# Units of row maxima placed by a table of work, 0 to 3 a step, with a fourth slot of stacks

### What is the reference?

```python
# layer 0 (causal), x is (2, 1024, 128), H = 16, dh = 8
q = x @ wq + x @ Aq @ Bq * LORA_SCALE; k = x @ wk; v = x @ wv + x @ Av @ Bv * LORA_SCALE
q, k = apply_rope(q), apply_rope(k)
scores = einsum('bhqd,bhkd->bhqk', q, k) / sqrt(dh)
attn = softmax(where(causal, -1e9, scores))
x = layernorm(x + einsum('bhqk,bhkd->bhqd', attn, v) @ wo)
# layer 1 (every query sees every key)
q, k, v = split((layernorm(x) * ln1_w + ln1_b) @ w_qkv)
y = x + (softmax(q @ k.T / sqrt(dh)) @ v) @ w_proj
# then a mixture of 8 experts, top 1, each 128 -> 512 -> 128 with gelu, and a last layernorm
```

### Which lines change?

The rule "two units a step, 13 steps ahead" goes. A table is made while the kernel is built: from the last step back, it places the last unit not yet placed at a step as long as VectorE's work there (units, joins, outputs, the closing of layer 0) stays below an amount that grows with TensorE's columns in the step, with up to 1,500 ns of difference carried to the step before, and at most three units a step. All units of a chunk lie at least 12,000 ns of the table's step lengths ahead of the chunk. A unit is also placed where the time since its group's stacks were loaded grows short. TensorE issues the first unit of a step ahead of the scores, the second between scores and values, and a third behind the values. The stacks get a fourth slot, so a fourth group is loaded at the start and each load may come a group earlier; the semaphores of the maxima rows are now one for each slot and chunk. To make room, the closing of layer 0 uses the buffers of the projection (`terms`, `rest`, `qk`) in place of its own, with eight tiles of `total` in place of sixteen. VectorE's `take_rest` goes ahead of the first unit of its step; it stood behind it.

```diff
-SLOTS = 3
-AHEAD = 5
+SLOTS = 4
...
-UPS = 2
-assert len(UNITS) == UPS * NS
+CHUNK_START = {(n, c): min(i for i, step in enumerate(STEPS) if step[:2] == (n, c)) for n in range(NG) for c in range(NCH)}
...
-LEAD = KB + AHEAD
-def unit_at(s, k):
-    u = UPS * (s + LEAD) + k
-    return u if u < len(UNITS) else None
...
-LOAD = {FIRST[n - 2] + 1: n for n in range(SLOTS, NG)}
...
+PE_STEP, PE_STEP_COLUMN, PE_UNIT, PE_UNIT_COLUMN = 300, 3.25, 15, 0.4
+DVE_UNIT, DVE_MASK, DVE_CHUNK, DVE_JOIN = 100, 100, 620, 450
+DVE_QUARTER = ((PRODUCT, 1950), (OUTER, 2300), (INNER, 1100), (REST_Q, 700), (REST_K, 700))
+WAY_OF_STACK = 8
+WAY_OF_MAXIMA = 12000
+MOST_UNITS = 3
+SHARE = (1.4, 1.1)
+SAVED = 1500
...
+def place_units():
+    steps, lasts, left, s, saved = {}, [], len(UNITS) - 1, NS - 1, 0
+    while left >= 0:
+        dve = DVE_CHUNK * (s in TURN_OUTPUTS) + sum(cost for at, cost in DVE_QUARTER if s in at)
+        share = SHARE[group_of(STEPS[max(s, 0)][0])[0]]
+        pe = share * (PE_STEP + PE_STEP_COLUMN * STEPS[s][4]) + saved if s >= 0 else 0
+        taken = []
+        while left >= 0 and len(taken) < MOST_UNITS:
+            n, pair, qb, ck, w, diag = UNITS[left]
+            start = CHUNK_START[n, qb // QPC]
+            if start <= s or sum(length for at, length in lasts if at < start) < WAY_OF_MAXIMA:
+                break
+            cost = 2 * (w + DVE_UNIT + DVE_MASK * diag) + DVE_JOIN * (left in LAST_UNIT.values())
+            more = share * (PE_UNIT + PE_UNIT_COLUMN * w)
+            of_group = left - min(i for i, unit in enumerate(UNITS) if unit[0] == n) + 1
+            urgent = n >= SLOTS and of_group > MOST_UNITS * (s - FIRST[n - SLOTS + 1] - WAY_OF_STACK)
+            if s >= 0 and dve + cost > pe + more and not urgent:
+                break
+            dve, pe = dve + cost, pe + more
+            taken.append(left)
+            left -= 1
+        steps[s] = taken[::-1]
+        lasts.append((s, max(dve, pe - saved, PE_STEP)))
+        saved = min(pe - dve, SAVED)
+        s -= 1
+    return steps
+
+UNITS_OF = place_units()
+LEAD = -min(UNITS_OF)
...
+LOAD = {}
+for n in range(SLOTS, NG):
+    free = max(FIRST[n - SLOTS + 1], STORED_AT.get(n, 0) + 2, *LOAD, 0)
+    LOAD[min(s for s in TURN_MAXIMA if s > free)] = n
...
         load(2)
+        load(3)
...
-                sp.wait_ge(st_ready, 2 * FIRST[n - 2])
+                sp.wait_ge(st_ready, 2 * FIRST[n - SLOTS + 1])
...
-            if unit_at(s, 0) is not None:
-                unit(unit_at(s, 0))
+            units = iter(UNITS_OF.get(s, []))
+            for u in itertools.islice(units, 1):
+                unit(u)
             if 0 <= s < NS:
...
                 scores(s, 0)
                 scores(s, 1)
-            if unit_at(s, 1) is not None:
-                unit(unit_at(s, 1))
+            for u in itertools.islice(units, 1):
+                unit(u)
             if 1 <= s <= NS:
                 values(s - 1)
+            for u in units:
+                unit(u)
...
-            for k in range(UPS):
-                if unit_at(s, k) is not None:
-                    unit(unit_at(s, k))
-                if (s, k) in JOIN_AT:
-                    join(*JOIN_AT[s, k])
-                if k == 0 and s in REST_Q:
-                    take_rest("q", *REST_Q[s])
-                if k == 0 and s in REST_K:
-                    take_rest("k", *REST_K[s])
+            if s in REST_Q:
+                take_rest("q", *REST_Q[s])
+            if s in REST_K:
+                take_rest("k", *REST_K[s])
+            for u in UNITS_OF.get(s, []):
+                unit(u)
+                if u in JOIN_AFTER:
+                    join(*JOIN_AFTER[u])
```

More of the change, by code:

```diff
@@ L1 @@
+import itertools
 from contextlib import ExitStack
@@ L83 @@
 NS = len(STEPS)
-UPS = 2
-assert len(UNITS) == UPS * NS
 FIRST = [min(i for i, step in enumerate(STEPS) if step[0] == n) for n in range(NG)] + [NS]
+CHUNK_START = {(n, c): min(i for i, step in enumerate(STEPS) if step[:2] == (n, c)) for n in range(NG) for c in range(NCH)}
 CHUNK_END = {(n, c): max(i for i, step in enumerate(STEPS) if step[:2] == (n, c)) for n in range(NG) for c in range(NCH)}
-LEAD = KB + AHEAD
-def unit_at(s, k):
-    u = UPS * (s + LEAD) + k
-    return u if u < len(UNITS) else None
[L97 to L100, removed]
 COPY_OUTPUTS = {e + 1: key for key, e in CHUNK_END.items()}
 TURN_OUTPUTS = {e + 2: key for key, e in CHUNK_END.items()}
-assert len(TURN_MAXIMA) == len(LAST_UNIT) and len(TURN_OUTPUTS) == len(CHUNK_END)
+assert len(TURN_OUTPUTS) == len(CHUNK_END)
 PREPARE = [FIRST[GROUPS * (b + 1)] + 3 for b in range(B)]
@@ L117 @@
 STORE = {PREPARE[b] + 16: b for b in range(B)}
-LOAD = {FIRST[n - 2] + 1: n for n in range(SLOTS, NG)}
 END = NS + 2
+PE_STEP, PE_STEP_COLUMN, PE_UNIT, PE_UNIT_COLUMN = 300, 3.25, 15, 0.4
[6 more added lines that the diff above has]
+SAVED = 1500
+LAST_UNIT = {(n, c): max(i for i, unit in enumerate(UNITS) if unit[0] == n and unit[2] // QPC == c)
+             for n in range(NG) for c in range(NCH)}
@@ new lines @@
+UNITS_OF = place_units()
+LEAD = -min(UNITS_OF)
+STEP_OF = {u: s for s, units in UNITS_OF.items() for u in units}
+JOIN_AFTER = {u: key for key, u in LAST_UNIT.items()}
+TURN_MAXIMA = {STEP_OF[u] + 1: key for key, u in LAST_UNIT.items()}
+STORED_AT = {LAYERS * GROUPS + GROUPS * b: s for s, b in STORE.items()}
+LOAD = {}
+for n in range(SLOTS, NG):
+    free = max(FIRST[n - SLOTS + 1], STORED_AT.get(n, 0) + 2, *LOAD, 0)
+    LOAD[min(s for s in TURN_MAXIMA if s > free)] = n
+assert len(TURN_MAXIMA) == len(LAST_UNIT)
@@ L122, in ring_order @@
+assert all(STEP_OF[u] > min(s for s, at in LOAD.items() if at == unit[0]) + 3
+           for u, unit in enumerate(UNITS) if unit[0] >= SLOTS)
 def ring_order():
@@ L125, in ring_order @@
     for s in range(-LEAD, END):
-        for k in range(UPS):
-            u = unit_at(s, k)
-            if u is not None:
-                order += [("unit", u, 0), ("unit", u, 1)]
+        for u in UNITS_OF.get(s, []):
+            order += [("unit", u, 0), ("unit", u, 1)]
         for what, at in (("maxima", TURN_MAXIMA), ("outputs", TURN_OUTPUTS), ("attn", TURN_ATTN),
@@ L343, in project @@
     bank, rot_bank = ([m["st"][:, CH * i:CH * i + CH] for i in k] for k in ((0, 2), (1, 3)))
-    straight, crossed, qk = sb("straight", [P, CH]), sb("crossed", [P, CH]), sb("qk", [P, 2, CH])
+    terms, qk = sb("terms", [P, 2, CH]), sb("qk", [P, 2, CH])
+    straight, crossed = terms[:, 0, :], terms[:, 1, :]
     parts = m["probs"][:].rearrange("p s j q -> p (s j q)").bitcast(BF16)[:, 0:2 * PARTS * B * T].rearrange(
@@ L404, in _ @@
                 dve.wait_ge(whole, n)
-            nc.vector.tensor_tensor(straight[:], bank[n % 2], w["cos"][:, tc], ALU.mult).then_inc(turned, 1)
-            nc.vector.tensor_tensor(crossed[:], rot_bank[n % 2], w["sin"][:, tc], ALU.mult).then_inc(turned, 1)
+            nc.vector.tensor_tensor(straight, bank[n % 2], w["cos"][:, tc], ALU.mult).then_inc(turned, 1)
+            nc.vector.tensor_tensor(crossed, rot_bank[n % 2], w["sin"][:, tc], ALU.mult).then_inc(turned, 1)
             dve.wait_ge(turned, 2 * n + 2)
@@ L411, in _ @@
                 dve.wait_ge(rest1, n - 1)
-            nc.vector.tensor_tensor(qk[:, n % 2, :], straight[:], crossed[:], ALU.add).then_inc(whole, 1)
+            nc.vector.tensor_tensor(qk[:, n % 2, :], straight, crossed, ALU.add).then_inc(whole, 1)
     @block.scalar
@@ L447, in project @@
     return dict(parts=parts, made=(part1, part2, part3), v_copied=v_copied, q2=w["q2"], k2=w["k2"], v2=w["v2"],
-                ready2=w["ready2"])
+                ready2=w["ready2"], rest=rest, terms=terms, qk=qk)
 def attention(nc, ctx, block, m, t, projected, sem):
@@ L473, in attention @@
     wo, lw, lb = m["closing"]["a1"]
-    aT = sb("aT", [P, NCH, CH])
-    total = sb("total", [P, TILES, P])
+    aT, rest = projected["terms"], projected["rest"]
+    total = projected["qk"][:].rearrange("p n (k d) -> p (n k) d", d=P)
     hat = m["x2"]
@@ L481, in attention @@
     parts = sb("parts", [P, 2, PARTS, T], BF16)
-    rest = sb("rest", [P, 2, CH])
     no_token = sb("no_token", [P, ROW])
     stacks_in = [sem(f"stacks_in{i}") for i in range(SLOTS)]
-    mrows_in = [sem(f"mrows_in{c}") for c in range(NCH)]
+    mrows_in = [[sem(f"mrows_in{i}_{c}") for c in range(NCH)] for i in range(SLOTS)]
     bank_made, bank_read = ([sem(f"bank{i}_{n}") for i in range(RING)] for n in ("made", "read"))
@@ L561, in send_maxima @@
                     sp.dma_start(qe[row:row + 1, n % SLOTS, c, :, :].rearrange("o i (k q) -> o (i k) q", q=P),
-                                 mparts[8 * half:8 * half + 8, n % SLOTS, c, p, :]).then_inc(mrows_in[c], 16)
+                                 mparts[8 * half:8 * half + 8, n % SLOTS, c, p, :]).then_inc(mrows_in[n % SLOTS][c], 16)
         first_parts = projected["parts"]
@@ L796, in _ @@
                     n, qc = STEPS[s][:2]
-                    pe.wait_ge(mrows_in[qc], M_IN * (n + 1))
```

(18 more changed lines are left out.)

### Where does the old version spend its time?

How to read it: one execution, slowest core, us unless ns; L and a number is a source line. 1 busy time by engine, 2 the same in 40 slices (tenths; PEclk the granted TensorE clock), 3 DMA queues, 4 the chain that set the end, 5 groups by cost and what they waited for, 6 DMA issues and landing times. The chain is left out here.

```text
span 871.4 us, 15330 instructions
## 1 busy us (share of the span) xinstructions
PE 696.5 (80%) x5342; PEld 260.9 (30%) x5343; DVE 651.7 (75%) x1620; ACT 472.1 (54%) x588; POOL 228.2 (26%) x443
## 2 busy tenths in 40 slices
PE   5714788688777878788889999999999999850995
PEld 2301222222222322222222222222222222350884
DVE  2948677686778677899978999999999993160464
ACT  1400465464544655466477777777777778610442
POOL 4210332422324332322211000000000000056486
PEclk9955799998988999999899999999999999955898
DMA  4242402102010401211012010101010000152231
GB/s 121 79 144 86 142 2 57 44 13 56 15 44 2 128 15 43 48 29 35 1 42 83 20 44 12 45 13 45 10 49 1 1 2 2 38 156 97 80 80 31
DMA packets 34215, 42.58 MB, mean 49 GB/s; under 512 B 8087, under 2 KB 23592, under 8 KB 34144
## 3 DMA queue, kind: packets, MB, share of 16 engines
q1 hardware_dynamic: 31936, 37.21, 15.2%
q0 software_dynamic: 1600, 3.36, 1.1%
q10 hardware_dynamic: 608, 1.07, 0.5%
HBM read 28.74 MB, written 12.93 MB: 48 GB/s over the span
## 5 line engine op out<-in xcount | busy, mean ns | idle before, releaser
L831 ACT ACTIVATE probs<-st 128x1024 f32<-128x1024 f32 x448 | 393.2, 930 | 230.0 <-PE st L695 227.5
L915 DVE TENSOR_REDUCE maxima<-mx 128x1 f32<-128x512 f32 x640 | 406.5, 685 | 48.3 <-PE mx L681 46.0
L681 PE MATMUL mx<-km,qm 64*128 64x512 bf16 (+3 forms) x896 | 172.9, 377 | 88.6 <-DVE maxima L915 40.2
L712 PE MATMUL po<-probs,vt 128*9 128x512 f32 (+3 forms) x1792 | 221.8, 568 | 25.7 <-POOL probs L619 25.1
L695 PE MATMUL st<-qm,km 64*128 64x512 bf16 (+3 forms) x896 | 163.7, 365 | 0.4
L695 PE MATMUL st<-qe,ke 64*128 64x512 bf16 (+3 forms) x896 | 163.9, 365 | 0.0
L681 PEld LDWEIGHTS mx<-km,qm 64*128 64x128 bf16 x896 | 51.6, 94 | 308.1 <-issue 159.1
L911 DVE CUSTOM_DVE_ANT_0 masked_scores<-mask,mx 128x128 f32<-128x128 f32 (+3 forms) x256 | 114.1, 484 | 34.5 <-PE mx L681 33.2
L600 POOL TENSOR_TENSOR mparts<-mrows,zeros 16x128 bf16<-16x128 f32 x32 | 14.4, 451 | 340.9 <-DVE mrows L928 340.9
L619 POOL TENSOR_SCALAR_AFFINE_SELECT probs<-probs 128x256 f32<-128x256 f32 x128 | 50.5, 403 | 126.6 <-ACT probs L831 125.4
L695 PEld LDWEIGHTS st<-qe,ke 64*128 64x128 bf16 x896 | 46.3, 96 | 42.9 <-issue 4.1
(11 more groups left out here) (167 smaller groups left out, 541.6 us busy)
## 6 DMA issues: line engine op xcount, KB each, us to landing
qm<-parts_q SPq DMA_DIRECT2D x64, 96.0 KB
km<-parts_k SPq DMA_DIRECT2D x64, 96.0 KB
w<-in_L_ffn_w SPq DMA_DIRECT2D x8, 512.0 KB, 7.6
qe<-mparts SPq DMA_DIRECT2D x192, 2.0 KB
slots<-no_token SPq DMA_DIRECT2D x1, 2955.5 KB, 11.5
moe_taken<-slots SPq DMA_DIRECT2D x23, 128.5 KB, 2.2
qm<-parts_q SPq DMA_DIRECT2D x32, 64.0 KB
km<-parts_k SPq DMA_DIRECT2D x32, 64.0 KB
```

The costliest lines, as they stand in the source:

```text
L681: nc.tensor.matmul(ring[to][:, 0:w], qm[rows, n % SLOTS, qb // QPC, pair, qb % QPC * P:qb % QPC * P + P], km[rows, n % SLOTS, pair, ck * C ...
L712: mm = nc.tensor.matmul(po[VW * j:VW * j + VD, q0:CH], vt[:, b, kb, H // 2 * half + PAIRS * g + pair, :], probs[:, (2 * s + pair) % PROBS, ...
L831: nc.scalar.activation(probs[:, (2 * s + pair) % PROBS, :, 0:w], st[pair][:, :, 0:w], ACT.Exp).then_inc(exp_done, 1)
L915: nc.vector.tensor_reduce(to, bank[:, 0:w], X, ALU.max).then_inc(bank_read[bank_of(key)], 1)
```

### How fast was the old version?

| what | value |
|---|---|
| median time | 872.75 us |
| the profiled execution's own time | 873.44 us |
| its span in the profile | 871.4 us |
| TensorE matmul busy | 696.5 us, 80% |
| VectorE busy | 651.7 us, 75% |
| ScalarE busy | 472.1 us, 54% |
| GpSimd busy | 228.2 us, 26% |
| reductions of units (L915) | 640, 406.5 us |
| reductions of diagonal units (L911) | 256, 114.1 us |
| exponentials (L831) | 448, 393.2 us |
| mean granted TensorE clock | 0.914 |

### Did it help?

Slower: a run takes 4.6% more time than it did.

The kernel with the change takes 913.42 us (910.76 to 914.5, 4 runs), beside 873.18 us for the kernel before in the same comparison: the ratio is 1.0456, with a 95% interval from 1.0431 to 1.0482. The change costs 40 us.

What follows compares the result with a forecast made beforehand. VectorE's row maxima were taken to set the attention phase's pace, saturated in layer 1 and partly idle in layer 0. 22 + 5 - 3 = 24 us off 872.75 gave 849 us, range 830 to 869.

Steps and rivals of the forecast that it cites:

- the 22 us to be won in layer 0: Layer 0's 96 steps: the table wins back about a quarter of 0.88 us VectorE idle time a step, 22 us.
- 5 us won in layer 1: Batch 1's closing work pushes five units into layer 0's gaps: 7 us off layer 1, 2 us paid in layer 0.
- 3 us lost at the start: Fourth load's sixteen transfers push the first maxima row about 9 us; 12.5 us before step 0 hides most, leaving 3 us.
- The closing steps: Steps with the closing norms: the table puts fewer units there, as part of the 22 us gain; no size of its own.
- The strongest way to slower: Three-unit steps stop in-order TensorE on three banks, 0.2 us in each of 224 steps; about 885 us, slower 0.11.
- as full as the prediction had it: Layer 1 steps: four reductions of 685 ns, 2.74 us, fill the step with a chunk's small work; VectorE saturated.

### Why was the prediction wrong?

- **The main cause.** The change moves units of maxima between steps, and a moved unit costs more where it lands than it gives back where it left. With the slots, loads and buffers of the change and the old two units a step the kernel took 877.7 us, with the table as well 913.4 us. The table alone up to step 109 costs 21.4 us over the two-unit kernel, from step 110 on 12.9 us, and the sum with the 4.8 us of the slots is 39.1 of the 40 us.
- **The failed step: the 22 us to be won in layer 0.** The prediction added up 22 us won in layer 0, 5 us won in layer 1 and 3 us lost at the start. It saw VectorE busy 28.76 us of 40 in layer 0, took the rest for wide steps that meet narrow units, and let the table win back a quarter of it. In place of that the table up to step 109 cost 21.4 us. A part of the idle time had another reason, which the trace of the kernel before already showed: TensorE waited 25.1 us in 12 waits for a mask of GpSimd, which stood behind five small operations of the split. With nothing but these two jobs in the other order the kernel before fell from 871.5 to 841.0 us, and VectorE's idle time in layer 0 from 73.7 to 42.1 us. The table counts VectorE's and TensorE's work and knows nothing of that wait. Nor did it win from the 42.1 us that are left: with the mask first in both kernels it makes layer 0 292.4 us long in place of 266.9, with 15.2 us more work for VectorE and 10.3 us more idle time. What those 42.1 us wait for, no run has separated.
- **The closing steps, which the prediction passed over.** It counted on the table to keep units away from the steps with the closing norms of layer 0 (most of them in steps 53 to 65 and 101 to 115), as if VectorE set their time. The units there turned out to cost little. In a kernel of two units a step, ten units taken out of steps 53 to 65 left their time at 54.8 us beside 54.3, and cost 14.4 us in the 25 steps ahead, where they were put. TensorE also waited 4.2 us for masks in steps 53 to 65 then, as a split had moved with the units, so a few us of return may be hidden. The change itself took 9.8 us of work out of these steps for 3.4 us of time. Twelve more taken out of steps 101 to 115 gave back 5.0 us and cost 12.7 us in steps 80 to 100. In all, these 22 units made the kernel 18.4 us slower, 896.2 beside 877.7 us. The table itself moves 11 units away from the first closing and 13 from the second, and thins out narrow steps besides, so this is likely most of its 21.4 us up to step 109. How the rest of it divides between three-unit wide steps and one-unit narrow ones, and what the third place behind the values costs, no run has separated.
- **The strongest way to slower was the right one, in the wrong size.** The prediction named steps of three units that stop TensorE on the banks, at 0.2 us a step and 0.11 of chance, and said about 885 us; its own terms, 872.75 - 27 + 44.8 + 3, give 893.6. In layer 1, where all steps are alike, four steps with 3, 1, 3 and 1 units took 12.95 us and with two each 11.65 us: 1.3 us for eight steps, or 0.16 us a step. The table counts on up to 1,500 ns being carried from step to step, and three banks hold one and a half units, after which the engine that is ahead stops. A light step still takes 2.4 to 2.8 us, for its scores, exponentials and values, where the two reductions of its unit take 1.28 us. So the price a step was about right, but the gain that was set against it wasn't there.
- **Right in kind: the late start.** The prediction counted 9 us of push for the first maxima row, from the sixteen transfers of the fourth load, and 3 us of delay for the first scores. In the kernel after, the row came 7.6 us later, TensorE waited 2.97 us for it, and the first scores came 3.0 us later. That the size fits so well is in part luck: with the same load and two units a step the row came 9.6 us later (85.1 in place of 75.5 us), the wait was 4.6 us, and the first exponential came 5.1 us later.
- **Missed: units pulled out of layer 1.** The prediction gave 5 us for five units. Twelve were pulled ahead of step 96, all of them out of the second closing, steps 101 to 115, where 16.1 us less of VectorE's work made 8.8 us; in steps 66 to 100, 10.0 us more of it cost 16.6 us. The 92 steps behind the closing took 15.0 us longer, 4.7 by more work for VectorE and 10.3 by more idle time. Nor was a step there quite as full as the prediction had it: six reductions back to back take 3.84 us, so four take 2.56 us and not 2.74.
- **The clock.** In the kernel after, eight multiplications with the values took 1.05 us at 158.65 us, with a granted clock of 1.00; after TensorE had waited 2.38 us for a mask, eight of the same size took 1.89 us at 164.21 us, with a granted clock of 0.50. Over steps 0 to 27 of this kernel the granted clock was 0.89, and in the order with the mask first 0.96; over steps 28 to 52 it went from 0.96 to 1.00. The Trainium skill, in TensorE: Matmul & The Clock Gate, under What's actually happening, gives the two levels as 1.2 and 2.4 GHz and has the array at the lower of them when it has been idle. The traces agree, with the 0.50 behind a wait and with a clock that rises in these stretches once their stalls are taken away.
- **Reading busy shares.** The Trainium skill, in Perfetto Trace Analysis, under Identifying the Most-Contended Engine, takes VectorE's occupancy as a fair measure and warns of TensorE's. In layer 1 this case agrees: in the kernel before, TensorE was shown busy 38.80 us of 40 beside VectorE at 38.32, and yet a step fell from 2.73 us (251.0 us for 92 steps) to 2.2 us (35.6 us for the last 16, 13 of them without units). In layer 0 neither share told of the stall; the list of waits did.

### What carries over to other kernels?

Before idle time of the busiest engine is called room, look in the list of waits for what ends it, on all engines. Here a good part of it was a stall behind a lightly used engine: moving work did not fill it, and the order of two jobs took it away. Work in steps that wait for something else costs little; moved to steps where its engine sets the pace it was paid in full and more, 14.4 us for 10.1 us of work. A schedule by a table of costs must know how far one step's surplus can be carried, which is bounded by the depth of the buffers between the engines, and what the least time of a light step is.

### What did the runs show that was not expected?

The two jobs of GpSimd in the other order took 31 us off the kernel before and 37 us off the kernel after, though the waits that they take away were 25.1 - 0.3 = 24.8 and 31.3 - 5.3 = 26.0 us. The rest comes with a higher granted clock, over layer 0 0.98 in place of 0.92 before and 0.97 in place of 0.90 after; how much of it the clock makes has not been measured. Ten units of maxima, 9.5 us of VectorE's work, in thirteen steps with closing norms had hardly any cost that could be seen.
